# Edge loop of a graph layer: one-hots by one comparison for four tiles, weighted on ScalarE; index copies on ScalarE

**Trace summary.** One profiled execution on the slowest core, in us unless ns is written; L12 is line 12 of the kernel. 1 busy time (PEld: TensorE's weight loads), 2 busy tenths in 40 slices (PEclk: granted clock), 3 DMA queues, 4 the chain that ended last, 5 costly groups with the idle time before them and its releaser, 6 DMA issues.

```text
span 904.1 us, 15857 instructions
## 1 busy us (share of the span) xinstructions
PE 766.9 (85%) x3850; PEld 413.5 (46%) x3850; DVE 692.9 (77%) x2042; ACT 421.2 (47%) x1115; POOL 484.3 (54%) x499
## 2 busy tenths in 40 slices
PE   0777489999999999999999999998967499999970
PEld 0652144444444444444444444445645466666640
DVE  8999559999999999999999999997654522222212
ACT  0579545555555555555555555554343012222220
POOL 9100277777777777777777777740000236655620
PEclk9988879999999999999999999999978589999995
DMA  9239233344444444444444433461562188666658
GB/s 215 63 115 264 64 101 100 109 130 135 135 127 123 122 123 122 123 130 132 128 133 136 140 99 99 99 107 47 166 216 80 37 237 206 128 124 126 121 109 301
DMA packets 57734, 119.18 MB, mean 132 GB/s; under 512 B 10091, under 2 KB 25151, under 8 KB 57415
## 3 DMA queue, kind: packets, MB, share of 16 engines
q0 software_dynamic: 28560, 69.91, 32.0%
q1 hardware_dynamic: 27865, 46.09, 16.8%
q10 hardware_dynamic: 1272, 2.73, 0.9%
HBM read 88.76 MB, written 25.22 MB: 126 GB/s over the span
## 4 chain that ended last, share of the span: by engine, by line
DVE 43%; PE 29%; issue 14%; DVEq 4%; DMA 4%; ACT 2%; POOL 1%; ACTq 0%; SPq 0%; POOLq 0%
PE ps L1549 7%; PE ps L1568 6%; DVE big L1072 6%; DVE big L1064 6%; DVE big L1097 5%; DVE big L1076 5%; DVE big L1070 5%; PE ps L1406 3%; PE ps L1392 3%; DVE big L1083 2%; DVE big L1067 2%; ACT big L784 2%; DMA add_tab<-big,sidx 2%; PE ps L1536 2%; DVE big L1014 1%
## 5 line engine op out<-in xcount | busy, mean ns | idle before, releaser
L1392 PE MATMUL ps<-wf,big 128*128 128x512 f32 x370 | 205.2, 637 | 10.2 <-DVE big L1050 8.0
L818 ACT ACTIVATE big<-big 128x128 f32<-128x128 f32 x555 | 176.8, 390 | 76.6 <-DVE big L1067 76.6
L1406 PE MATMUL ps<-big,onehot 128*64 128x256 f32 x1480 | 200.5, 391 | 11.8 <-ACT big L818 8.7
L639 POOL DMA_INDIRECT big<-node_tab,big x185 | 177.8, 961 | 57.2 <-issue 52.4
L629 POOL DMA_INDIRECT big<-edge_tab,idx x144 | 146.9, 1020 | 55.1 <-issue 30.5
L1406 PEld LDWEIGHTS ps<-big,onehot 128*64 128x64 f32 x1480 | 93.8, 136 | 155.1 <-issue 131.1
L1097 DVE TENSOR_TENSOR big<-big,ps 128x512 f32 x185 | 125.2, 677 | 0.4 <-DVE big L1097 0.4
L674 POOL DMA_INDIRECT big<-y_tab,eidx x35 | 34.3, 980 | 126.9 <-DVE eidx L1256 116.5
L1072 DVE TENSOR_TENSOR big<-ps,big 128x384 f32<-128x384 f32 x185 | 101.2, 547 | 0.0
L683 POOL DMA_INDIRECT add_tab<-big,sidx x35 | 55.4, 1583 | 68.2 <-ACT big L908 57.2
L629 POOL DMA_INDIRECT big<-edge_tab,idx_all x41 | 42.4, 1035 | 91.7 <-DVE idx_all L1039 79.5
(11 more groups left out here) (247 smaller groups left out, 1081.8 us busy)
## 6 DMA issues: line engine op xcount, KB each, us to landing
big<-in_L_ffn_w_dram SPq DMA_DIRECT2D x32, 512.0 KB, 5.1
big<-zero SPq DMA_DIRECT2D x1, 5120.0 KB, 31.3
big<-node_tab,big POOLq DMA_INDIRECT x185
add_tab<-zero SPq DMA_DIRECT2D x5, 500.0 KB
big<-add_tab ACTq DMA_DIRECT2D x5, 500.0 KB, 6.9
big<-add_tab SPq DMA_DIRECT2D x5, 500.0 KB, 5.4
out_dram<-big SPq DMA_DIRECT2D x5, 500.0 KB, 5.1
edge_tab<-big SPq DMA_DIRECT2D x1, 2380.0 KB
```

Of the source, the lines that this page charges most:

```text
L639: nc.gpsimd.indirect_dma_start(xg[:, slot, :, :].rearrange("p a c -> p (a c)"), None, node_tab, bass.IndirectOffsetOnAxis(ap=rec_u[:, m4, ...
L818: ins = nc.scalar.activation(msg[:, t, 5 + i, :], msg[:, t, 8, :], ACT.Copy, scale=rec[:, m4, t, R_U + i:R_U + i + 1])
L1392: mm(ps[:, t % 2, :], h[:, b, 128 * t:128 * t + 128], wf2[:].rearrange("p g c -> p (g c)"), start=True, stop=False)
L1406: ins = mm(ps[COLS * half:COLS * half + COLS, 2 + t, 256 * part:256 * part + 256], lanes, msg[:, t, 4 * half + 2 * part:4 * half + 2 * par ...
```

**Timings so far.**

| | before |
|---|---|
| median of 3 runs | 906.1 us |
| the profiled execution: its time / its span | 905.86 / 904.1 us |
| PE busy | 766.9 us (85%) |
| DVE busy | 692.9 us (77%) |
| ACT busy | 421.2 us (47%) |
| POOL busy | 484.3 us (54%) |
| mean granted TensorE clock | 0.944 |

**Reference program.**

```python
xs = x[:, :C] @ (W_in2f_s / np.sqrt(C))                 # C = 128
xv = jnp.einsum('nci,cf->nfi', ...) / np.sqrt(C)
sj, vj = xs[idx_j], xv[idx_j]                           # gathered rows
Yv = Y1_SCALE * u                                       # u: unit vector of the edge
h = shifted_softplus(f_ij @ Wf1 + bf1)
W = (h @ Wf2 + bf2) * rcut_ij[:, None]
m_s = s2 * W[:, :2 * F]
m_v = (v2.reshape(e, 2 * F, 3) * W[:, 2 * F:4 * F, None]).reshape(e, 6 * F)
...
agg = jax.ops.segment_sum(x_ij, idx_i, num_segments=n)
```

**Modification.** The one-hot of a tile was one operation of VectorE: compare, then multiply by the weight. Now VectorE compares four tiles at once into `lanes`, after it has made the next group's `h`, and ScalarE multiplies each tile by its weight into `onehot`, at fixed places in its list. The place of the one-hot in VectorE's list is taken by the first term of the next tile's dot product. The gathered node rows of a group are marked by two semaphores, one for the first tile and one for the rest. The index copies go from GpSimd (two in four groups) to ScalarE (one in each group).

```diff
...
                     nc.gpsimd.indirect_dma_start(
                         xg[:, slot, :, :].rearrange("p a c -> p (a c)"), None, node_tab,
                         bass.IndirectOffsetOnAxis(ap=rec_u[:, m4, t, R_DST:R_DST + 1], axis=0)
-                    ).then_inc(s_xgin[m4 % 2], 16)
+                    ).then_inc((s_xgrest if t else s_xgfirst)[m4 % 2], 16)
             pool.wait_ge(s_idx, 1)
             pool.wait_ge(s_rect, 48)
...
             gather_xg(0, 0, 0, 0)
             def step(q, m4, n4, n2):
-                if not isinstance(q, int) and m4 in (1, 2):
-                    first, count = (3, 1) if m4 == 1 else (0, 3)
-                    nc.gpsimd.tensor_copy(idx16[:, first:first + count, :].rearrange("p m t -> p (m t)"),
-                                          idx_all[:, bass.ds(HALF * (q + 2), count * HALF)]).then_inc(s_idx16, 1)
-                    wait_apart(pool, s_idx16, 2 * n4 - (2 if m4 == 1 else 1), s_pool_tick)
+                if not isinstance(q, int):
+                    wait_apart(pool, s_idx16, q - PEEL + 1, s_pool_tick)
                 if not beyond(q + 2):
                     gather_rec(q + 2, (m4 + 2) % 4, n4 + (m4 + 2) // 4, n2 + 1)
                 gather_xg(q + 1, (m4 + 1) % 4, n4 + (m4 + 1) // 4, n2 + (m4 + 1) // 2 - m4 // 2)
             halves(pool, step)
-            pool.wait_ge(s_xgin[HALVES % 2], 64 * (HALVES // 2) + 16 * REST)
+            pool.wait_ge(s_xgfirst[HALVES % 2], 16 * (HALVES // 2 + REST))
             pool.wait_ge(s_eidx, 1)
...
             nc.scalar.copy(idx_f[:], ps[:, 1, 0:2 * WIDE]).then_inc(s_steps, 1)
+            def copy_index(q, m4):
+                nc.scalar.copy(idx16[:, m4, :], idx_all[:, bass.ds(HALF * (q + 4), HALF)]).then_inc(s_idx16, 1)
             def copy_features(q):
                 act.wait_ge(s_recT, q + 1)
...
                     ins = nc.scalar.activation(msg[:, t, 5 + i, :], msg[:, t, 8, :], ACT.Copy,
                                                scale=rec[:, m4, t, R_U + i:R_U + i + 1])
                 ins.then_inc(s_msga, 1)
+            def weigh(q, m4, t):
+                if t == 0:
+                    act.wait_ge(s_lanes, q + 1)
+                wait_if(act, s_scat, HALF * (q - 2) + t + 1)
+                slot = HALF * (m4 % 2) + t
+                nc.scalar.activation(onehot[:, slot, :], lanes[:, slot, :], ACT.Copy,
+                                     scale=rec[:, m4, t, R_W:R_W + 1]).then_inc(s_onehot, 1)
             act.wait_ge(s_winf, 48)
             act.preload_act_table_set("natural_log_exp_and_others")
...
             softplus_exp(0)
             softplus_ln(0)
             copy_features(1)
+            weigh(0, 0, 0)
+            weigh(0, 0, 1)
             def step(q, m4, n4, n2):
                 scaled(q, m4, 0)
+                weigh(q, m4, 2)
+                weigh(q, m4, 3)
                 scaled(q, m4, 1)
                 softplus_exp(q + 1)
                 softplus_ln(q + 1)
...
                 if not beyond(q + 2):
                     copy_features(q + 2)
                 scaled(q, m4, 3)
+                weigh(q + 1, (m4 + 1) % 4, 0)
+                if not is_last(q + 1):
+                    weigh(q + 1, (m4 + 1) % 4, 1)
+                if not isinstance(q, int) or PEEL - 2 <= q < PEEL:
+                    copy_index(q, m4)
             halves(act, step)
             scaled(HALVES, HALVES % 4, 0)
             chain[0] = 2 * (HALVES + 1)
...
                 wait_if(dve, s_w, HALF * (q - 1))
                 v.scalar_tensor_tensor(h[:, b, :], sp_t[:, 2, :], -LN2, sp_t[:, 0, :], ALU.add, ALU.add).then_inc(s_h, 1)
+            def first_term(q, m4, n2, t):
+                if t == 0:
+                    dve.wait_ge(s_xgfirst[m4 % 2], 16 * n2 + 16)
+                if t == 1:
+                    dve.wait_ge(s_xgrest[m4 % 2], 48 * n2 + 48)
+                slot = HALF * (m4 % 2) + t
+                v.tensor_scalar(dot[:, 0, :], xg[:, slot, 1, :], rec[:, m4, t, R_U:R_U + 1], None, ALU.mult).then_inc(s_dot, 1)
             def messages(q, m4, n4, n2, t):
                 T = HALF * q + t
...
                 W = ps[:, t % 2, :].rearrange("p (g c) -> p g c", g=4)
                 m = msg[:, t, :, :]
                 found = None
-                if t == 0:
-                    dve.wait_ge(s_xgin[m4 % 2], 64 * n2 + 16 * (REST if is_last(q) else HALF))
-                v.tensor_scalar(dot[:, 0, :], xs[:, 1, :], u[:, R_U:R_U + 1], None, ALU.mult).then_inc(s_dot, 1)
                 dve.wait_ge(s_w, T + 1)
                 wait_if(dve, s_scat, T - 3)
                 v.tensor_tensor(m[:, 0:9:8, :], W[:, 0:2, :], xs[:, 0:1, :].broadcast_to([128, 2, C]),
...
                 if t == 0:
                     found = buckets(q)
                 dve.wait_ge(s_dot, 2 * T + 2)
-                link3 = v.scalar_tensor_tensor(dot[:, 2, :], xs[:, 3, :], u[:, R_U + 2:R_U + 3], dot[:, 1, :],
-                                               ALU.mult, ALU.add)
-                link3.then_inc(s_dot3, 1)
-                if not is_last(q) and (t < REST or not is_last(q + 1)):
-                    one_hot(q + 1, (m4 + 1) % 4, n4 + (m4 + 1) // 4, t)
+                v.scalar_tensor_tensor(dot[:, 2, :], xs[:, 3, :], u[:, R_U + 2:R_U + 3], dot[:, 1, :],
+                                       ALU.mult, ALU.add).then_inc(s_dot3, 1)
+                if not is_last(q):
+                    if t + 1 < HALF:
+                        first_term(q, m4, n2, t + 1)
+                    else:
+                        first_term(q + 1, (m4 + 1) % 4, n2 + (m4 + 1) // 2 - m4 // 2, 0)
                 dve.wait_ge(s_dot3, T + 1)
                 v.tensor_tensor(m[:, 4, :], W[:, 2, :], dot[:, 2, :], ALU.mult).then_inc(s_msgv, 1)
                 return found
...
                 to = agg[:, bass.ds(bucket, 1), :].rearrange("p o m -> p (o m)")
                 v.tensor_tensor(to, to, ps[:, 2 + t, :], ALU.add).then_inc(s_acc, 1)
-            def one_hot(q, m4, n4, t):
-                slot = HALF * (m4 % 2) + t
-                if t == 0:
-                    dve.wait_ge(s_recin[m4], 64 * n4 + 16 * (REST if is_last(q) else HALF))
-                wait_if(dve, s_scat, HALF * (q - 2) + t + 1)
-                v.tensor_scalar(onehot[:, slot, :], iota_f[:, 0:COLS], rec[:, m4, t, R_SRC:R_SRC + 1],
-                                rec[:, m4, t, R_W:R_W + 1], ALU.is_equal, ALU.mult).then_inc(s_onehot, 1)
-            for t in range(HALF):
-                one_hot(0, 0, 0, t)
+            def lanes_of(q, m4, n4):
+                dve.wait_ge(s_recin[m4], 64 * n4 + 16 * (REST if is_last(q) else HALF))
+                wait_if(dve, s_onehot, HALF * (q - 1))
+                count = REST if is_last(q) else HALF
+                to = lanes[:, HALF * (m4 % 2):HALF * (m4 % 2) + count, :]
+                v.tensor_tensor(to, iota_f[:, 0:COLS].unsqueeze(1).broadcast_to([128, count, COLS]),
+                                rec[:, m4, 0:count, R_SRC:R_SRC + 1].broadcast_to([128, count, COLS]),
+                                ALU.is_equal).then_inc(s_lanes, 1)
+            lanes_of(0, 0, 0)
             make_h(0, 0)
+            first_term(0, 0, 0, 0)
             dve.wait_ge(s_agg0, 16)
             def step(q, m4, n4, n2):
...
                         bucket = got
                     if t == 2:
                         make_h(q + 1, (m4 + 1) % 2)
+                        lanes_of(q + 1, (m4 + 1) % 4, n4 + (m4 + 1) // 4)
                     if t >= LAG or not (isinstance(q, int) and q == 0):
                         accumulate(HALF * q + t - LAG, (t - LAG) % HALF, bucket[t])
             halves(dve, step)
```

More of the change, by code:

```diff
@@ L224, in build @@
         onehot = sb("onehot", [128, 8, COLS])
+        lanes = sb("lanes", [128, 8, COLS])
         loop = carve(shared)
@@ L321, in build @@
         s_recin = [sem(f"s_recin{b}") for b in range(4)]
-        s_xgin = [sem(f"s_xgin{b}") for b in range(2)]
+        s_xgfirst = [sem(f"s_xgfirst{b}") for b in range(2)]
+        s_xgrest = [sem(f"s_xgrest{b}") for b in range(2)]
         s_onehot = sem("s_onehot")
+        s_lanes = sem("s_lanes")
         s_recT = sem("s_recT")
```

**Outcome.** The edit saved 1.1% of the run time.

The changed kernel takes 896.1 us (median of 4 runs, 894.63 to 899.99) against 906.3 us before (median of 4): the ratio is 0.9893, with a 95% interval of 0.9876 to 0.9911. The profiled execution took 894.83 us. The prediction was 898.5 us, in a range of 890 to 905 us.

A forecast was written before the change was run, and what follows sets the result against it. The prediction took VectorE to pace a group at 10.77 us before, and TensorE to become the bound after. Losing 0.17 us in each of 46 groups, 7.8 us in all, gave 898 us; it predicted 898.5 us, range 890 to 905 us.

The forecast's parts named there:

- VectorE set the pace before, and the relief came through: Edge loop: VectorE sets the 10.77 us group; removing 0.92 us and adding about 0.42 us leaves it about 10.3 us.
- TensorE becomes the bound, and of its two waits only that for `h` goes: TensorE in the edge loop: the 0.17 us wait for `h` goes in each group, the 0.24 us wait for ScalarE stays.
- The 10.36 us that the forecast left TensorE without both waits: TensorE's time for a group in the edge loop: 10.77 us less its waits for `h` and for ScalarE's scaled products.
- The rest becomes idle time behind ScalarE's fourth product: Edge loop: VectorE's saving beyond 0.17 us a group becomes idle; ScalarE's fourth scaled product still stands behind the feature copy.
- The work added to ScalarE fits: ScalarE, edge loop: four weightings and the index copy, at most 1.35 us, fit into 3.12 us idle before the feature copy.
- GpSimd's index copies are not what ends a group: GpSimd, edge loop: it loses index copies, for which it stood idle 0.43 us a group; no time gained from this.

**Why the prediction was right, and where it was not.**

**VectorE set the pace before, and the relief came through: right.** The forecast was that VectorE, rid of four one-hots, would need some 0.5 us less a group. Taking four one-hots of 0.23 us from it and adding one comparison left VectorE about 0.58 us less a group; the comparison held it for 0.34 us, from 404.26 to 404.60, not the 0.42 us assumed. With the index copies alone moved and VectorE's work as before, the kernel took 905.7 us against 905.1 us, and a group 10.75 us as before.

**TensorE becomes the bound, and of its two waits only that for `h` goes: right, with one size off.** TensorE waited for `h`, the softplus that VectorE completes, and for ScalarE's products. The wait for `h` was sized at 0.17 us by the idle column, and a group became 0.22 us shorter. From the start of the sums ahead of the filter matmul to the start of that matmul were 1.25 us before (409.91 to 411.16) and are 1.01 us now (404.12 to 405.13): 0.24 us, more than the idle column has. 46 groups of 0.17 us were 7.8 us in the forecast; the loop became 9.7 us shorter and the kernel 10.2 us. The 10.36 us that the forecast left TensorE without both waits went by the idle column too: with the second wait gone as well a group took 10.22 us.

**The rest becomes idle time behind ScalarE's fourth product: right.** That product stands behind a copy that waits for TensorE's transpose, and this wait even grew, from 6.3 us in 280 us to 8.9 us in 270 us: the filter matmul between the transpose and the sums starts its weights earlier than before and is 0.1 us shorter, and the sums then stand for the same 1.76 us chain. With the product moved ahead of the copy the wait vanished, a group took 10.22 us, and the kernel 888.2 us. With one more operation of VectorE in each group, 0.22 us, the changed kernel took 893.8 us, no more than without it.

**The work added to ScalarE fits: right.** Two pairs of weightings hold it for 0.48 us each (408.83 to 409.31 and 410.28 to 410.76) and the index copy for 0.08 us, 1.04 us in all against the forecast's bound of 1.35 us, and `h` did not come later.

**"GpSimd's index copies are not what ends a group": true of the kernel before, and the step that was missing.** The forecast gave them no time and would have stood at 898 us without moving them. Measured, the same change with the copies left on GpSimd took 911.0 us, 0.56% slower than before. That the forecast still came out is luck in this point: the change happened to move the copies as well. With the copies back on GpSimd, VectorE waited 23.7 us for gathered rows, against 9.7 us with them on ScalarE and 6.3 us before the change. By an estimate GpSimd's list is then 10.9 us: eight gathers are 10.0 us, its copies 0.4 us, and gathers lengthened beside VectorE's operations 0.5 us, above the 10.53 us that the other engines need. The trace of the kernel before had such a list in it: the same gathers and copies, and 0.4 us of lengthening (means 1027 and 957 ns), are 10.8 us, no shorter than the 10.75 us of a group, so nothing showed that GpSimd could go faster. Why the kernel with the copies back is slower than the one before, and not equal to it, was not tested; two groups of 15.56 and 14.98 us, each with a long wait for rows (2.98 and 3.57 us), are 9.5 us of its loop over the usual pace.

**The main cause.** VectorE paced a group at 10.75 us and GpSimd stood right behind it; the change relieves both, and TensorE with one wait on ScalarE paces it at 10.53 us. Relieving GpSimd alone gave 905.7 us, relieving VectorE alone 911.0 us, both 896.1 us, against 905.1 to 906.3 us before. Of what relieves VectorE, the work taken off it and the dot product's first term moved ahead were not run apart.

**What to carry to other kernels.**

Where several engines run abreast, add up the whole list of each for one step, gaps between its instructions included, before putting a price on relieving one: the gain can end at the next list, and the two reliefs may be worth something only together. A gather that comes just in time costs nothing while the consumer is slow; make the consumer faster, and a late gather becomes a wait. For the size of a wait, compare start-to-start distances with and without it, not the idle column alone.

**What the runs showed of the hardware.**

A gather's issue on GpSimd lengthens when it starts beside some operations of VectorE. Timeline of the changed kernel, 400 to 424 us:

```profile
402.77 0.94 POOL L642 DMA_INDIRECT big<-node_tab,big  x1 [0.30 <-issue]
...
403.67 0.68 DVE L1072 SCALAR_TENSOR_TENSOR big<-big 128x512 f32<-128x512 f32 x1
...
404.02 1.49 POOL L642 DMA_INDIRECT big<-node_tab,big  x1 [0.30 <-DVE big L1112]
...
404.26 0.42 DVE L1135 TENSOR_TENSOR lanes<-iota_f,big 128x256 f32<-128x256 f32 x1
```

The gather that starts during the making of `h`, with the new comparison right behind, takes 1.49 us instead of 0.94; the same place in the next group takes 1.47 us. With the copies back on GpSimd one that starts with `h` takes 1.75 us. Both operations read two operands from SBUF. What counts is what VectorE does when the gather starts: in the loop of the changed kernel, from 140 to 600 us, all 38 gathers that start while `h` is written take 1.26 to 1.75 us, and the 275 that start during a product of 384 elements with the filters or an addition to the sums (lines 1099 and 1126), which read one operand from PSUM, take 0.94 to 0.96 us, though most overlap an operation with two SBUF operands later, as the one at 402.77 does. The Trainium skill, page "SBUF — State Buffer", section "Who interferes with whom", says that a VectorE instruction with two SBUF inputs contends with a GpSimd instruction that reads SBUF; the trace agrees, with 0.3 to 0.8 us for a gather that starts with `h`, if the issue of a gather counts as such an instruction, which no run shows. That the two contend for a port is argued from this alone; no run moved the operations apart.

So GpSimd's rows look full at any pace: in the changed kernel it has 207 gathers in 270 us and no long wait, yet with the product moved it had 211 in the same time. With the copies alone moved from the kernel before, its edge gathers lengthened from 1.02 to 1.11 us in the mean and its rows stayed full. How long its records last says little of whether it sets the pace; whether VectorE waits for rows does.

The granted TensorE clock was 1.00, that is 2.4 GHz, throughout the loop of the changed kernel from 250 us on, also after a wait of VectorE of 2.74 us for rows until 495.86 us, where TensorE was still busy for 4.02 of 5 us; with the copies back on GpSimd it fell to 0.73 in, and to 0.59 after, 5 us in which TensorE was busy for 1.97 us.
